# Mixing on ScalarE and GpSimd, the inverse square root through PSUM, new slots, and attention scores on half the rows

### What does this kernel compute?

```python
x = x + attn_a(_layernorm(x))   # 16 heads of 8: rotary, a norm per head, softmax over 256 keys
x = x + ffn(_layernorm(x))
x = x + attn_b(_layernorm(x))   # 4 heads of 32, window of 64, and a memory that takes one gradient step
x = x + ffn(_layernorm(x))

def ffn(x):
    x_prev = concatenate([zeros, x[:, :-1]], axis=1)
    xr = mu_r * x + (1.0 - mu_r) * x_prev
    xk = mu_k * x + (1.0 - mu_k) * x_prev
    return sigmoid(xr @ W_r.T) * (square(relu(xk @ W_k.T)) @ W_v.T)

# in attn_b, with dh = 32 and mask = (j <= i) & (j > i - 64)
logits = einsum('bhqd,bhkd->bhqk', q, k) / sqrt(dh)
attn = softmax(where(mask, logits, -1e30))
```

### Which lines change?

First phase. The mixing of each token with the one before it was folded into two weights per gate, with two matmuls each; now ScalarE scales the transposed features by `mu` and by `1 - mu` (four copies out of PSUM, the latter one column to the right), GpSimd adds them, and one matmul per gate remains. The eight steps of the inverse square root keep three of their intermediates in PSUM (`psvr`, `psyv`, `psh` in `psB`) in place of SBUF. The transposes of `Z` and `FZ` go to `psC` in place of `psB`. Several operations change places in the slots of every engine.

Second phase. The score matmuls and the mask matmul are over 64 rows each, the two pairs of heads on the two halves, into two PSUM banks; the results of `er` and `wo` move into the bank `psM`. `wo` and ScalarE's `sw` are placed later, and `dw1` earlier in every second slot.

```diff
@@ first phase, TensorE: ffn_kr, z_t, fz_t
-            for back in range(2):
-                nc.tensor.matmul(psA[:, 0:T], wk_t[:, back, :], FZT[:, b % 2, 1 - back:1 - back + T], start=(back == 0), stop=(back == 1))
-            for t in range(NT):
-                for back in range(2):
-                    at = t * P + 1 - back
-                    mm = nc.tensor.matmul(psA[:, T + t * P:T + (t + 1) * P], FZT[:, b % 2, at:at + P], wr_t[:, back, :], start=(back == 0), stop=(back == 1))
+            nc.tensor.matmul(psA[:, 0:T], wk_t[:], FX[:, 1, :], start=True, stop=True)
+            for t in range(NT):
+                mm = nc.tensor.matmul(psA[:, T + t * P:T + (t + 1) * P], FX[:, 0, t * P:(t + 1) * P], wr_t[:], start=True, stop=True)
...
-                mm = nc.tensor.transpose(psB[:, t * P:(t + 1) * P], Z[:, t, :], ident[:])
+                mm = nc.tensor.transpose(psC[:, t * P:(t + 1) * P], Z[:, t, :], ident[:])
...
-                mm = nc.tensor.transpose(psB[:, t * P:(t + 1) * P], FZ[:, t, :], ident[:])
+                mm = nc.tensor.transpose(psC[:, t * P:(t + 1) * P], FZ[:, t, :], ident[:])
@@ first phase, ScalarE: fz_t
-            nc.scalar.activation(FZT[:, b % 2, 1:1 + T], psB[:, 0:T], ACT.Copy).then_inc(S["fzT"], 1)
+            for i in (1, 0):
+                nc.scalar.activation(FC[:, i, :], psC[:, 0:T], ACT.Copy, scale=vecs[:, 4 + i:5 + i]).then_inc(S["fzT"], 1)
+                nc.scalar.activation(FP[:, i, 1:T], psC[:, 0:T - 1], ACT.Copy, scale=past[:, i:i + 1]).then_inc(S["fzT"], 1)
@@ first phase, GpSimd
+        def mix(b):
+            wait(pool, "fzT", b, per=4)
+            wait(pool, "kr_ps", b - 1)
+            for i in (1, 0):
+                nc.gpsimd.tensor_tensor(FX[:, i, :], FC[:, i, :], FP[:, i, :], ALU.add).then_inc(S["mixed"], 1)
@@ first phase, VectorE: rsqrt
-                nc.vector.tensor_tensor(hn[:], hr[:], hr[:], ALU.mult).then_inc(S["hrstd"], 1)
+                nc.vector.tensor_tensor(psyv, hr[:], psvr, ALU.mult).then_inc(S["hrstd"], 1)
             elif k == 2:
-                nc.vector.tensor_tensor(hn[:], hn[:], vr[:], ALU.mult).then_inc(S["hrstd"], 1)
+                nc.vector.tensor_tensor(hn[:], psyv, hr[:], ALU.mult).then_inc(S["hrstd"], 1)
...
@@ second phase, TensorE: scores
-            nc.tensor.matmul(psL[:], identb[:], maskb[:, 1 if b == 0 else 0, :], start=True, stop=False, skip_group_check=True)
             for pair in range(2):
-                for blk in range(2):
-                    mm = nc.tensor.matmul(psL[:, 2 * pair + blk, :], QT[:, b % 2, pair, 2 * t + blk, :], KT[:, b % 2, t:t + 3 + blk:2 + blk, :],
+                rows = slice(64 * pair, 64 * pair + 64)
+                nc.tensor.matmul(psL[:, pair, 0:T], identb[rows, :], maskb[rows, 1 if b == 0 else 0, :], start=True, stop=False, skip_group_check=True)
+            for blk in range(2):
+                for pair in range(2):
+                    rows = slice(64 * pair, 64 * pair + 64)
+                    mm = nc.tensor.matmul(psL[:, pair, blk * P:(blk + 1) * P], QT[rows, b % 2, pair, 2 * t + blk, :], KT[rows, b % 2, t:t + 3 + blk:2 + blk, :],
                                           start=False, stop=True, skip_group_check=True)
@@ second phase, TensorE: slot
             if tile(s):
                 z1(s)
+            if tile(s - 1) and s % 2 == 0:
+                dw1(s - 1)
             if tile(s - 1):
                 er(s - 1)
+            if tile(s):
+                wo(s)
+            if tile(s - 1) and s % 2 == 1:
+                dw1(s - 1)
             if tile(s + 2):
                 scores(s + 2)
-            if tile(s - 1):
-                dw1(s - 1)
...
-            if tile(s + 1):
-                wo(s + 1)
@@ second phase, ScalarE: slot
-            if tile(s):
-                sw(s)
             if s % 2 == 0 and seg((s + 2) // 2):
                 qk((s + 2) // 2)
             if tile(s):
                 tanh(s)
             if tile(s - 1):
                 er(s - 1)
+            if tile(s):
+                sw(s)
```

More of the change, by code:

```diff
@@ L51, in fixed_b @@
     w1f, wf = sb("w1f", [P, HID]), sb("wf", [P, 3, P])
-    maskb = sb("maskb", [P, 2, NB * P], BF16)
+    maskb = sb("maskb", [P, 2, T], BF16)
     b1col, b2col = sb("b1col", [P, NC]), sb("b2col", [P, 1])
@@ L84, in phase_a @@
     ow, ow0, vbP = sb("ow", [P, P]), sb("ow0", [P, P]), sb("vbP", [P, P])
-    wr_t, wk_t, wv_t = sb("wr_t", [P, 2, P]), sb("wk_t", [P, 2, P]), sb("wv_t", [P, P])
+    wr_t, wk_t, wv_t = sb("wr_t", [P, P]), sb("wk_t", [P, P]), sb("wv_t", [P, P])
+    past = sb("past", [P, 2])
     half = sb("half", [P, 1])
@@ L111, in phase_a @@
     fst6, fmv, fs = sb("fst6", [P, NT, 6]), sb("fmv", [P, NT, 2]), sb("fs", [P, NT])
-    FZ, FZT = sb("FZ", [P, NT, P]), sb("FZT", [P, 2, 1 + T])
+    FZ, FC, FP, FX = sb("FZ", [P, NT, P]), sb("FC", [P, 2, T]), sb("FP", [P, 2, T]), sb("FX", [P, 2, T])
     KR, KA = sb("KR", [P, T]), sb("KA", [P, T])
@@ L119, in phase_a @@
     ctx.close()
+    psvr, psyv, psh = psB[:, 64:128], psB[:, 128:192], psB[:, 192:256]
     def semaphore(name):
@@ L125, in phase_a @@
     S = {n: semaphore(n) for n in """
-        zeros wall wprep bias_ps bcol vbP obias_ps obias xb prep
+        zeros wall bias_ps bcol vbP obias_ps obias xb prep
         stats affine rstd rr zm z zT_ps zT q_ps vp_ps rad v radclip erad
@@ L129, in phase_a @@
         s0_ps s1_ps max mxT_ps mT mh ml e0_ps e1_ps exp pv_ps ot otT_ps recip on onT_ps onT outp_ps x1
-        fstats faffine frstd fzm fz fzT_ps fzT kr_ps krelu th kact v_ps gv x2""".split()}
+        fstats faffine frstd fzm fz fzT_ps fzT mixed past kr_ps krelu th kact v_ps gv x2""".split()}
     def ring(name, n):
@@ L164, in phase_a @@
     LATE = [(ow0[:], dram["out_w0"]), (ebias[:], dram["out_b"].partition_broadcast(P)), (ow[:], dram["out_w"]),
-            (wr_t[:, 1, :], dram["W_rT"]), (wk_t[:, 1, :], dram["W_kT"]), (wv_t[:], dram["W_vT"])]
+            (wr_t[:], dram["W_rT"]), (wk_t[:], dram["W_kT"]), (wv_t[:], dram["W_vT"])]
     INITS = [(KS[64 * s + SHIFT_ROW:64 * s + SHIFT_ROW + 2, :, :, :].rearrange("r u p t -> r u (p t)"), dram["ones16"].unsqueeze(1).broadcast_to([2, UK, NP * T])) for s in range(2)]
@@ L233, in body @@
                 max_rows_out(c - 3)
+            if on(c - 1):
+                gather(c - 1)
             if on(c + 2):
                 load_next(c + 2)
-            if on(c - 1):
-                gather(c - 1)
             if on(c - 3):
                 max_rows_in(c - 3)
+            if on(c - 6):
+                store(c - 6)
             if on(c):
                 parts(c)
-            if on(c - 6):
-                store(c - 6)
         yield from steps(body)
@@ L307, in z_t @@
             wait(pe, "z", b)
-            wait(pe, "fzT", b - 7)
-            if 1 <= b < 7:
-                wait(pe, "vareps", b - 1)
+            wait(pe, "fzT", b - 7, per=4)
+            if b == 1:
+                pe.wait_ge(S["obias"], 1)
+            if 2 <= b < 4:
+                wait(pe, "v", b - 1)
+            if 4 <= b < 6:
+                wait(pe, "mT", b - 4)
+            if b == 6:
+                wait(pe, "on", b - 6)
             for t in range(NT):
-                mm = nc.tensor.transpose(psB[:, t * P:(t + 1) * P], Z[:, t, :], ident[:])
+                mm = nc.tensor.transpose(psC[:, t * P:(t + 1) * P], Z[:, t, :], ident[:])
             mm.then_inc(S["zT_ps"], 1)
@@ L328, in proj_v @@
             wait(pe, "x1", b - 6)
[L329 to L334, removed]
+            if b < 6:
+                wait(pe, "zT", b)
             for t in range(NT):
@@ L348, in var @@
             wait(pe, "normed", b - 1)
-            if b == 0:
-                wait(pe, "zT", b)
             for t in range(NT):
@@ L357, in hr_t @@
             wait(pe, "spread", b)
-            wait(pe, "zT", b + 1)
-            if b == B - 1:
-                wait(pe, "fzT", b - 6)
+            wait(pe, "hrstd", b, per=8)
             for t in range(NT):
@@ L378, in on_t @@
             wait(pe, "on", b)
-            wait(pe, "on", b)
+            wait(pe, "zT", b + 6)
+            if b >= B - 6:
+                wait(pe, "fzT", b - 1, per=4)
             for t in range(NT):
@@ L392, in fz_t @@
             wait(pe, "fz", b)
[L393 to L397, removed]
+            wait(pe, "on", b + 1)
+            if b == B - 1:
+                wait(pe, "x1", b)
             for t in range(NT):
-                mm = nc.tensor.transpose(psB[:, t * P:(t + 1) * P], FZ[:, t, :], ident[:])
+                mm = nc.tensor.transpose(psC[:, t * P:(t + 1) * P], FZ[:, t, :], ident[:])
             mm.then_inc(S["fzT_ps"], 1)
         def ffn_kr(b):
-            wait(pe, "fzT", b)
+            wait(pe, "mixed", b, per=2)
             if b == 0:
-                pe.wait_ge(S["prep"], 5)
+                pe.wait_ge(S["prep"], 3)
             wait(pe, "square", b + 6)
@@ L436, in body @@
                         pv(c - 5, 3)
-                if p == 1:
                     if on(c - 3):
```

(138 more changed lines are left out.)

28 lines of the change are left out of this document (4 added, 24 removed).

### What did one profiled run look like?

One profiled execution on the slowest core, in us unless ns is written; L12 is line 12 of the kernel. 1 busy time (PEld: TensorE's weight loads), 2 busy tenths in 40 slices (PEclk: granted clock), 3 DMA queues, 4 the chain that ended last, 5 costly groups with the idle time before them and its releaser, 6 DMA issues.

```text
span 1494.8 us, 32951 instructions
## 1 busy us (share of the span) xinstructions
PE 1361.5 (91%) x10627; PEld 909.5 (61%) x10690; DVE 1139.0 (76%) x2898; ACT 913.8 (61%) x2490; POOL 448.9 (30%) x753
## 2 busy tenths in 40 slices
PE   4689999999999999876899999999999999999997
PEld 3345555555555555544566666666666665788885
DVE  5778888888888888842677777777777776678886
ACT  2267777777777777763465555655555554555553
POOL 4334555555555555322010000000000000132332
PEclk8679999999999999998999999999999999999998
DMA  2222222333332332200010010100000001122221
GB/s 73 70 64 54 77 77 71 81 94 96 78 77 77 77 77 74 70 13 19 18 33 23 22 45 23 33 22 22 23 24 31 22 15 33 54 86 83 85 83 35
DMA packets 101966, 79.78 MB, mean 53 GB/s; under 512 B 13780, under 2 KB 94996, under 8 KB 101796
## 3 DMA queue, kind: packets, MB, share of 16 engines
q1 hardware_dynamic: 100948, 77.51, 19.1%
q10 hardware_dynamic: 848, 0.15, 0.1%
HBM read 49.83 MB, written 27.79 MB: 52 GB/s over the span
## 4 chain that ended last, share of the span: by engine, by line
PE 66%; DVE 11%; issue 7%; POOL 3%; ACT 2%; SPq 2%; DMA 1%; DVEq 0%; POOLq 0%; ACTq 0%
DVE a_MX L632 6%; PE b_psL L1065 5%; PE b_psZ L1101 4%; PE b_psD L1040 4%; PE a_psV L295 4%; PE b_g L1087 4%; PE b_psZ L1050 4%; PE d_psO L1601 4%; PE b_g L1074 4%; PE d_psH L1593 3%; PE a_psS L268 3%; PE b_psM L1130 2%; PE b_psR L1094 2%; PE a_psE L281 2%; PE b_psR L1080 2%
## 5 line engine op out<-in xcount | busy, mean ns | idle before, releaser
L632 DVE TENSOR_REDUCE a_MX<-a_psS 128x4 f32<-128x1024 f32 x256 | 313.0, 1223 | 57.0 <-PE a_psS L268 54.9
L493 ACT ACTIVATE a_PT<-a_psE 128x512 f32<-128x512 f32 x512 | 278.2, 599 | 73.2 <-PE a_psE L281 69.6
L295 PE MATMUL a_psV<-a_PT,a_VX 128*32 128x256 f32 x2048 | 139.4, 390 | 0.5 <-ACT a_PT L493 0.5
L268 PE MATMUL a_psS<-a_KS,a_QS 48*128 48x256 f16 x1024 | 104.0, 282 | 38.6 <-DVE a_MX L632 36.2
L1461 POOL TENSOR_TENSOR b_SWB<-b_b2col,b_SW 128x128 f32<-128x128 f32 x65 | 26.1, 401 | 316.1 <-ACT b_SW L1208 316.1
L1236 ACT ACTIVATE b_HT<-b_psR 128x512 f32<-128x512 f32 x65 | 38.8, 597 | 121.0 <-PE b_psR L1080 121.0
L1334 DVE SCALAR_TENSOR_TENSOR b_DZ<-b_U,b_psD 128x512 f32<-128x512 f32 x65 | 44.7, 688 | 80.6 <-PE b_psD L1040 79.1
L281 PE MATMUL a_psE<-a_QS,a_KS 50*128 50x256 bf16 x1024 | 100.0, 272 | 5.2 <-ACT a_PT L493 4.4
L268 PEld LDWEIGHTS a_psS<-a_KS,a_QS 48*128 48x128 bf16 x1024 | 30.2, 95 | 118.4 <-issue 57.8
L1242 ACT ACTIVATE b_PR<-b_psL,b_mx 128x128 f32<-128x128 f32 x260 | 92.3, 365 | 6.4 <-DVE b_mx L1358 6.4
L1065 PE MATMUL b_psL<-b_KT,b_QT 128*128 128x128 f32 x520 | 69.3, 277 | 22.5 <-issue 18.6
(11 more groups left out here) (275 smaller groups left out, 3443.6 us busy)
## 6 DMA issues: line engine op xcount, KB each, us to landing
a_KS<-kparts SPq DMA_DIRECT2D x64, 192.0 KB
a_QS<-qparts SPq DMA_DIRECT2D x128, 96.0 KB
qparts<-a_QP SPq DMA_DIRECT2D x64, 96.0 KB, 2.3
a_X<-x_in SPq DMA_DIRECT2D x32, 128.0 KB, 2.6
kparts<-a_KP SPq DMA_DIRECT2D x64, 64.0 KB, 2.1
x<-a_X SPq DMA_DIRECT2D x32, 128.0 KB, 2.1
b_X<-x SPq DMA_DIRECT2D x32, 128.0 KB, 2.2
zT<-b_XT SPq DMA_DIRECT2D x32, 128.0 KB, 1.7
```

Of the source, the lines that this page charges most:

```text
L268: mm = nc.tensor.matmul(psS[:, s, t, :], QS[rows, b % UK, p, t * P:(t + 1) * P], KS[rows, b % UK, p, :], start=True, stop=True)
L295: mm = nc.tensor.matmul(psV[32 * h:32 * h + 32, 0:T], VX[:, b % UV, kt, at:at + 32], PT[:, gg, kt, h, :], start=(gg == 0 and kt == 0), sto ...
L493: nc.scalar.activation(PT[:, g % 2, :, h + s, :], psE[s][:], ACT.Exp).then_inc(S["exp"], 1)
L632: nc.vector.reduce_max(MX[:, b % 2, :].rearrange("q (s n) -> q s n", s=2)[:, :, 2 * p:2 * p + 2], psS[:], AX.X).then_inc(S["max"], 1)
```

### What were the times without the change?

| what | value |
|---|---|
| median of three runs | 1497.44 us |
| the profiled execution, its own time | 1496.58 us |
| its span in the trace | 1494.8 us |
| granted TensorE clock, mean of the span | 0.968 |
| busy: TensorE, VectorE, ScalarE, GpSimd | 91%, 76%, 61%, 30% of the span |
| first phase | from 0 to about 640 us |
| second phase | from about 640 to about 1240 us |

### What did the forecast say?

Both phases were taken as bound by TensorE. Savings of 28 + 39 + 8 = 75 us gave a forecast of 1422 us, range 1398 to 1455 us, with a 0.94 chance of faster by over 0.2%.

### Faster or slower?

Run time went down by 3.1%.

The changed kernel takes 1452.29 us (median of four runs, 1450.29 to 1453.22) against 1497.78 us; the recorded ratio of the two is 0.9691, with a 95% interval from 0.9677 to 0.9705 (the two medians alone divide to 0.9696). The profiled execution's span is 1450.0 us against 1494.8 us, with the same mean granted clock of 0.968.

A forecast was written before the change was run, and what follows sets the result against it.

The forecast's parts named there:

- First phase, 28 us forecast: Gates' matmuls take 1.95 us per step; dropping half their passes saves about 0.97 us, 31 us over 32 steps, counted as 28.
- has the same number of operations and stays just below TensorE: First phase: VectorE, busy 389.80 of 440 us, keeps its operation count and stays just below TensorE.
- Scores and mask on half the rows, 39 us forecast: Second phase: about 0.5 us saved per tile on scores, 0.1 us on the mask matmul; 0.6 us times 65 tiles.
- New order in the second phase, 8 us forecast: `sw` no longer stands before ScalarE's copy of `QT`: 0.2 to 0.4 us per segment, about 8 us over 32 segments.
- The way to the other side: First-phase copies and transposes in `psC` lengthen steps some 2 us, halves do not overlap: about 1550 us; slower had chance 0.04.

### Why was the prediction right in direction and range, with a gain 30 us too large?

The main cause of the 45.5 us: TensorE has less to do in both phases, and in the first the saving arrives only because VectorE was relieved too. A step of the first phase went from 19.07 to 18.23 us. With the new slots alone it is 19.15 us, with the mixing as well 19.10 us, with the inverse square root in PSUM in place of the mixing 18.71 us, and only with both 18.23 us. In the second phase the scores on half the rows give 0.68 us of the 0.90 us per segment of two tiles.

- First phase, 28 us forecast from the gates' halved matmuls: 24 us measured up to its last step. The size came near, but by luck, since the reason was incomplete. The step that failed is that VectorE "has the same number of operations and stays just below TensorE". The number was the same, their time was not: beside GpSimd's additions for the mixing, and the operation that these push later, small VectorE operations with all their inputs in SBUF stood still. With the root's intermediates put back into SBUF the nine operations took 3.26 us per step in place of 2.40 us, and the kernel 1474.41 us, 22 us more. The forecast gave the root in PSUM no worth; without it the mixing would have shortened a step by 0.05 us. The sum of these operations, 2.4 us in both traces, hid this: before the change two of them were held beside GpSimd, after it another one.
- Scores and mask on half the rows, 39 us forecast: 22 us measured (with full rows alone put back, 1474.05 us). This term was mis-sized, by 17 of the 30 us: 0.6 us per tile was an estimate by halving a duration of 1.05 us that overlaps its neighbour. By starts the scores went from 0.89 to 0.54 us and the mask from 0.22 to 0.12 us, 0.45 us, and 0.11 us of it was lost on the matmuls before and after. The Trainium skill (TensorEngine Tiling (Array Packing), section "Key Properties") says that a change of the tiling mode drains TensorE; the trace agrees in so far as the matmul ahead of the half-row ones grew from 0.86 to 0.96 us and the one behind from 0.44 to 0.49 us.
- New order in the second phase, 8 us forecast from ScalarE's copy `sw` no longer standing ahead of its copy of `QT`: 0.22 us per segment on full rows, about 7 us. Right in size. The 0.62 us that TensorE's score matmuls stood idle in each segment before the change is gone, but that `sw` did it was not tried alone. With the gradient matmul `dw1` put back behind the scores in every slot a segment takes 16.53 us in place of 16.02 us, so without that move the order would have cost some 0.3 us per segment (an estimate that takes the 0.68 us for the half rows as the same there).
- Not in the sum: the drain between the phases, 6.3 us longer. Some 4.5 us of it belong to the mixing: the drain is 4.4 us shorter without it. The chain that ended last in the drain (start us, us, what), before and then after the change, shows how:

```profile
685.22 0.62 POOL a_FZ L857
685.88 0.45 PE a_psB L399 x2
686.79 1.13 PE a_psA L410 x4
```

```profile
664.22 0.61 POOL a_FZ L860
664.83 2.14 issue
667.00 1.40 POOL a_FX L827 x2
```

  From the end of `FZ` to the gates' matmuls it was 0.95 us; now it is 3.6 us to the end of the additions (transposes, four copies, two additions). A full step hides them behind other sequences, and here little is left to hide them: between 640 and 710 us TensorE waited 4.1 us for these additions. The other 2 us stay open; they are there with the slots, the bank and the second phase changed, and the root and the mixing not. TensorE's granted clock also fell in the drain, to 0.50 (1.2 GHz) in the windows from 680 to 700 us, around a wait of 3.1 us for the additions, where the lowest window of 10 us before the change showed 0.67. Without the mixing it fell to 0.50 as well (700 to 710 us). Whether that lengthened the drain or followed from it stays open.
- The way to the other side, longer steps by the copies on ScalarE and the shared bank, did not come. ScalarE went from 339.86 to 372.90 us busy of 440, and in 320 us TensorE's matmuls waited 1.1 us for its exponentials and 2.8 us, about 0.16 us per step, for the new copies out of the shared bank.

### What carries over to other kernels?

Count a moved operation's time on the engine that receives it and also on the engine that works beside it: GpSimd's new work was paid by VectorE, 0.82 us per step, until most of the small operations had one input in PSUM. Where two engines alternate (scores, row maximum), what relieves one can bring next to nothing while it burdens the other (0.05 us here), so undo parts in pairs before crediting one. Measure a stretch between operations that kept their place in the program. Size a matmul by the distance of starts, not by its recorded duration, and set something aside for the matmuls next to it and for the fill and drain of the pipeline, where a longer chain is not hidden.

### What did the runs show of the hardware that was not expected?

A VectorE operation of 0.22 us (128x64, both inputs in SBUF) that starts beside a GpSimd operation of 0.6 to 0.75 us takes up to 0.65 us and ends within 0.1 us of it; the same operation with one input in PSUM takes 0.22 to 0.23 us throughout. A step with a single input in SBUF was late too, 0.37 us against 0.22 us from PSUM. The Trainium skill (SBUF — State Buffer, section "Who interferes with whom") says that a VectorE instruction with two SBUF inputs contends with a GpSimd instruction that reads SBUF; the trace agrees, with the update of `hr` at 0.63 us against 0.22 us.
